# Attention with another table for its filler matmuls, part of it in the banks of the first network product

## The edit

`PLAN` gets other contents, with 17 starred words among its four query blocks; the steps at which the rotated halves are loaded, at which GpSimd applies the rotation and at which the second inverse sums are stored are moved to fit. No instruction is added or left out otherwise.

```diff
@@ -44,46 +44,46 @@
 ROW_GROUPS = P // PE_ROWS
 QK = (0, 2, 1, 3)
 GAPS = 2
-ROTATE_AT = (5, 6, 5, 6)
-ROPE_AT = (5, 6, 6, 6)
+ROTATE_AT = (5, 4, 6, 4)
+ROPE_AT = (5, 4, 6, 6)
 SUMS_AT = (6, 2)
-R_STORE_AT = (7, 2)
+R_STORE_AT = (7, 3)
 R_LOAD_AT = (7, 3)
 Y_AT = 7
 N_PAIRS = (2, 4, 8, 8)
 PLAN = (
-    (("sc:0", "pv0 t1:0"),
-     ("t1:1 t1:2", "sc:1 t1:3 t1:4"),
-     ("", "sc:2 t1:5 t1:6"),
-     ("r1 sc:3", ""),
-     ("t1:7 qk:0", "pv1 qk:2"),
-     ("v:0", "qk:1 qk:3"),
-     ("o t0:0", "r0"),
-     ("v:1 t0:1", "")),
-    (("sc:0 sc:1", ""),
-     ("sc:2 sc:3 sc:4", ""),
-     ("sc:5 pv0 r1", "t1:0 v:1"),
-     ("sc:6", ""),
-     ("sc:7 t1:1 qk:0 pv1", "qk:2"),
-     ("qk:1 qk:3", "o t0:0"),
-     ("t0:1 t0:2", ""),
-     ("r0 v:0 t0:3", "")),
-    (("sc:0 sc:1", "pv0 v:1 sc:2"),
+    (("sc:0", "sc:1* sc:2* pv0"),
      ("", "sc:3"),
-     ("t1:0 t1:1 t1:2 t1:3 r1", "sc:4"),
-     ("sc:5", ""),
-     ("sc:6", "sc:7"),
-     ("qk:0 pv1 qk:2 v:0", "t0:0 qk:1"),
-     ("t0:1", "t0:2 qk:3"),
-     ("t0:3 t0:4", "r0 o t0:5")),
-    (("sc:0", "pv0 v:0 v:1 t1:0 t1:1"),
-     ("t1:2", "sc:1"),
-     ("r1 t1:3", ""),
-     ("qk:0 t1:4", ""),
-     ("t1:5", "pv1 qk:2"),
-     ("t0:0 o t0:1 qk:1 t0:2", "qk:3"),
-     ("t0:3 t0:4", "r0 t0:5"),
-     ("t0:6 t0:7", "")),
+     ("t1:0 t1:1", ""),
+     ("r1", "t1:2* t1:3 t1:4"),
+     ("", "t1:5 t1:6* qk:0 qk:2 qk:1"),
+     ("", "t1:7 qk:3"),
+     ("pv1", "r0* v:0 v:1"),
+     ("", "t0:0 o* t0:1")),
+    (("", "sc:0 pv0* sc:1 sc:2* sc:3"),
+     ("t1:0", "sc:4"),
+     ("", "sc:5* r1 sc:6* sc:7"),
+     ("t1:1 qk:0", ""),
+     ("qk:2 qk:1", "qk:3"),
+     ("pv1 t0:0 o t0:1 t0:2", ""),
+     ("t0:3", "v:1"),
+     ("r0 v:0", "")),
+    (("sc:0", "sc:1 sc:2* pv0* sc:3"),
+     ("", "sc:4"),
+     ("", "sc:5"),
+     ("", "sc:6"),
+     ("r1 t1:0 t1:1", "sc:7 v:1* qk:0 t1:2"),
+     ("t1:3 qk:2", "qk:1 pv1* qk:3"),
+     ("t0:0", "o t0:1* t0:2 r0"),
+     ("t0:3 v:0 t0:4 t0:5", "")),
+    (("sc:0", "pv0 v:0 v:1* t1:0 t1:1"),
+     ("t1:2", "sc:1* t1:3 qk:0"),
+     ("t1:4", ""),
+     ("r1 qk:2", ""),
+     ("t1:5", "qk:1"),
+     ("", "pv1 t0:0 t0:1 t0:2 t0:3 qk:3 t0:4"),
+     ("t0:5 t0:6", "t0:7"),
+     ("r0", "o")),
 )
 S, SD = 8, 16
 E, I = 16, 64
```

## What the kernel has to compute

```python
def _forward(x, w_qkv, w_o, log_p, log_a, w1, b1, w2, b2):
    qkv = jnp.dot(x, w_qkv).reshape(Bx, Lx, 3, H, D)
    ...
    q = _apply_rope(q, cos, sin)
    k = _apply_rope(k, cos, sin)
    scores = jnp.einsum('bhid,bhjd->bhij', q, k) * scale
    ...
    kerple = -p * jnp.log1p(a * dist[None])
    attn_t = jnp.transpose(scores, (0, 2, 3, 1))
    ...
    combined = jnp.concatenate([attn_t, kerple_t], axis=-1)
    hdn = jax.nn.gelu(jnp.dot(combined, w1) + b1, approximate=False)
    refined = jnp.dot(hdn, w2) + b2
    refined = jnp.transpose(refined, (0, 3, 1, 2))
    scores = scores + kerple[None] + refined
    ...
    weights = jax.nn.softmax(scores, axis=-1)      # causal
    out = jnp.einsum('bhij,bhjd->bhid', weights, v)
    return jnp.dot(out, w_o)
...
xn = _layernorm(x, axis=-1)
x = x + _L0_attn_ref(xn, ...) + _L0_ffn_ref(xn, ...)
```

## Where the time went without the edit

| | before |
|---|---|
| time, median of 3 runs | 1835.85 us (1826.99 to 1841.83) |
| profiled execution, its own time | 1835.83 us |
| its span | 1834.0 us |
| TensorE matmul busy | 1616.9 us (88%) |
| VectorE busy | 1146.0 us (62%) |
| ScalarE busy | 1059.9 us (58%) |
| GpSimd busy | 521.0 us (28%) |

### Its profile

How to read it: one execution, slowest core, us unless ns; L and a number is a source line. 1 busy time by engine, 2 the same in 40 slices (tenths; PEclk the granted TensorE clock), 3 DMA queues, 4 the chain that set the end, 5 groups by cost and what they waited for, 6 DMA issues and landing times.

```text
span 1834.0 us, 55968 instructions
## 1 busy us (share of the span) xinstructions
PE 1616.9 (88%) x23504; PEld 908.3 (50%) x23504; DVE 1146.0 (62%) x2678; ACT 1059.9 (58%) x1953; POOL 521.0 (28%) x411
## 2 busy tenths in 40 slices
PE   4788888884799999998999899899989998998997
PEld 2233333223555555565466555655664565556545
DVE  5766666522566666666666666666666666666654
ACT  2778787860355645565564556456645645565564
POOL 0000000002334323422352343234323423433331
PEclk8899999986789999999999999999999999999999
DMA  3333333314556455636554654556365545645550
GB/s 90 131 110 110 110 109 110 104 64 137 139 180 183 111 161 178 180 105 175 181 147 118 183 177 129 167 165 184 109 178 184 149 113 173 189 128 169 156 172 18
DMA packets 235361, 260.25 MB, mean 142 GB/s; under 512 B 111976, under 2 KB 183272, under 8 KB 234984
## 3 DMA queue, kind: packets, MB, share of 16 engines
q1 hardware_dynamic: 231600, 256.14, 46.3%
q10 hardware_dynamic: 3512, 0.54, 0.2%
HBM read 130.52 MB, written 92.54 MB: 122 GB/s over the span
## 4 chain that ended last, share of the span: by engine, by line
PE 49%; ACT 11%; DVE 6%; issue 5%; DMA 2%; POOL 2%; SPq 1%; DVEq 0%; ACTq 0%; POOLq 0%
PE p_up L1475 14%; PE p_gap L1388 8%; PE p_gap L1411 6%; PE p_gap L1429 6%; PE p_gap L1372 5%; PE p_down L1454 5%; ACT pr L1188 4%; ACT hid L1199 4%; PE p_gap L1486 3%; DVE std L1221 3%; ACT L1199 2%; PE p_gap L1441 2%; DMA rsb<-r_scratch 2%; DVE pT L1278 1%; DVE pr L1303 1%
## 5 line engine op out<-in xcount | busy, mean ns | idle before, releaser
L1199 ACT ACTIVATE hid<-p_up,cols 128x160 f32<-128x160 f32 (+31 forms) x512 | 331.2, 698 | 459.4 <-PE p_up L1475 458.7
L1164 POOL TENSOR_TENSOR pr<-xa,ker_mask 128x32 f32<-128x32 f32 (+31 forms) x256 | 333.6, 1315 | 427.7 <-DMA xa<-s_scratch 329.0
L378 ACT ACTIVATE e_hid<-p_hid,b1c 128x1024 f32<-128x1024 f32 x256 | 268.9, 1113 | 85.5 <-PE p_hid L662 84.8
L1188 ACT ACTIVATE pr<-pr,nmx 128x80 f32<-128x80 f32 (+31 forms) x512 | 256.9, 504 | 98.6 <-DVE nmx L1303 98.5
L1221 DVE TENSOR_SCALAR std<-p_gap 128x512 f32<-128x512 f32 (+1 forms) x352 | 210.5, 638 | 154.8 <-PE p_gap L1388 151.6
L1278 DVE COPY pT<-p_gap 128x512 f32<-128x512 f32 x320 | 214.5, 688 | 96.5 <-PE p_gap L1411 92.2
L1388 PE MATMUL p_gap<-kk,raw 64*128 64x384 f32 (+3 forms) x1024 | 231.0, 483 | 46.6 <-DVE std L1221 23.1
L1411 PE MATMUL p_gap<-a_ident,pr 128*128 128x128 f32 x1280 | 194.8, 283 | 25.8 <-DVE std L1221 13.9
L1303 DVE CUSTOM_DVE_ANT_0 pr<-p_down,pr 128x80 f32<-128x80 f32 (+31 forms) x512 | 199.3, 427 | 28.9 <-PE p_down L1454 25.0
L1475 PE MATMUL p_up<-ker_rows,w_up 32*64 32x16 f32 (+31 forms) x4096 | 181.9, 410 | 32.7 <-ACT hid L1199 32.7
L1139 POOL TENSOR_TENSOR raw<-raw,rot 128x512 f32<-128x512 f32 x64 | 81.5, 1274 | 427.9 <-DMA rot<-raw_sin 427.9
(11 more groups left out here) (111 smaller groups left out, 1593.1 us busy)
## 6 DMA issues: line engine op xcount, KB each, us to landing
s_scratch<-std SPq DMA_DIRECT2D x112, 512.0 KB, 3.7
gs<-gT_scratch SPq DMA_DIRECT2D x128, 256.0 KB
rot<-raw_sin SPq DMA_DIRECT2D x256, 128.0 KB, 2.8
s_scratch<-std SPq DMA_DIRECT2D x64, 384.0 KB, 3.6
rsb<-r_scratch SPq DMA_DIRECT2D x128, 128.0 KB, 3.4
xa<-s_scratch SPq DMA_DIRECT2D x8, 512.0 KB, 5.3
xa<-s_scratch SPq DMA_DIRECT2D x8, 496.0 KB, 4.4
xa<-s_scratch SPq DMA_DIRECT2D x8, 480.0 KB, 4.6
```

The source lines that it names most:

```text
L378: nc.scalar.activation(hid[:, j % AB], p_hid[:, j % HB], ACT.Gelu, bias=b1c[:, ep:ep + 1])\
L1164: nc.gpsimd.tensor_tensor(pr[:, 2 * s:2 * s + 2, w], xa[:, s % RING, :, wx], ker_mask[:, :, wx], ALU.add)\
L1188: nc.scalar.activation(pr[:, t, keys(ib, t)], pr[:, t, keys(ib, t)], ACT.Exp, scale=-1.0, bias=nmx[:, t:t + 1], accum_out=sums[:, t:t + 1] ...
L1199: nc.scalar.activation(hid[:, t // 2 % 2, two, 0:n_keys], p_up[:, two, 0:n_keys], ACT.Gelu, bias=cols[:, 3:4]).then_inc(gelu_done, 1)
```

## Timing with the edit

Faster: a run takes 2.7% less time than it did.

| | before | after |
|---|---|---|
| time, median | 1831.42 us (4 runs) | 1782.39 us (4 runs, 1779.72 to 1786.65) |
| ratio | 1 | 0.9728, 95% interval 0.9675 to 0.9781 |
| profiled execution, its span | 1834.0 us | 1780.7 us |
| TensorE busy in attention, from 480 us on | 1250.15 us | 1222.92 us |
| TensorE idle in attention | 103.85 us | 77.78 us |

The change makes the kernel 49 us faster, 2.7%.

A forecast was written before the change was run, and what follows sets the result against it. The prediction took TensorE as the limit in attention, with only its 103.85 us of idle time to win. 1835.85 us - 24 won + 4 given back = about 1816 us; range 1792 to 1850 us in 8 of 10 cases.

The forecast's parts named there:

- Only TensorE's 103.85 us of idle time can be won: Attention from 480 us on: matmuls, their sizes and number stay, so only TensorE's 103.85 us idle there is winnable.
- its chain of waits: In attention, score matmuls alternate with evictions: 1.11 us, then 0.70, then 1.72 us.
- The side fills recover about half of the 48.3 us of waits behind VectorE's reads, 24 us: Attention: about 24 of a batch's 128 bank fills go to p_up's banks, recovering 24 us of 48.3 us waits.
- those five kinds of wait: TensorE waiting for VectorE's reads: 22.1 + 13.9 + 6.1 us behind score evictions, 3.5 + 2.7 us behind transposed copies.
- 4 us are given back: Attention: side units wait for their step's GELU, the next up for VectorE's reads; fewer units between some ups: 4 us.
- The way to the other side: Side reads queue in VectorE, next up waits 0.4 us longer on 104 steps: 42 us, 1854 us; slower by over 1%: 0.20.

## Looking back

### Why the prediction was wrong

The forecast was 1816 us, 20 us less than before; measured were 49 us less (ratio 0.9728), below the range's end of 1792 us. The direction was right, and so was the aim at TensorE's waits behind VectorE's reads. The bound on what can be won was wrong, and two terms were mis-sized.

**The main cause of the outcome.** With score pairs and other units in the banks of `p_up`, TensorE hardly waits for VectorE's evictions any more (42.1 us before, 4.1 us after), and in the new order these banks cost little waiting of their own (15 us). The two pay only together. The new table without its stars took 1873.7 us, 2.4% more than before; the old table with 22 bank fills of a batch starred took 1887.5 us, and with 17 of them 1848.8 us; the new table with its stars took 1782.4 us. In the new order the starred banks are thus worth 91 us. A part of the losses on the old table is a lower granted clock, but the finding does not hang on it: in batches at a clock of 1.00, 22 stars on the old table cost 3.0 us of a batch and 17 gained 1.0 us, while the stars in the new order gained 11.2 us. The seven score pairs of a batch and its ten single units share the gain: with the pairs alone the kernel took 1822.5 us and with the singles alone 1847.5 us, but in a batch at a clock of 1.00 they gave 5.5 and 5.4 us. The new order puts score pairs one behind another in place 1, where a GELU has just freed two banks of `p_up` at once, and follows starred units with others in the gap banks, behind which their reads by VectorE can end.

**"Only TensorE's 103.85 us of idle time can be won".** This step failed. The forecast put the change of busy time at nothing, since the matmuls stay the same. Attention's idle time fell by 26.1 us, and its busy time, for the same matmuls, by 27.2 us. The busy share of the rows held time in which only half of a pair was at work. A score pair is two halves of 64 rows that run beside each other; where VectorE frees the pair's two banks one after the other, 0.47 us apart, the second half starts 0.47 us later, and the pair is recorded with 1.37 us in place of 0.92 us, with no idle time between the halves. The forecast's own rows had the sign: its chain of waits has two pairs of the same shape, 1.11 and 1.72 us long. When TensorE waited for both banks ahead of a pair, with all else as before, the busy time of the score matmuls went from 231.0 to 194.1 us and the idle time before them from 46.6 to 89.3 us. The new order without stars makes the same point: it had the idle time of the kernel before (103.5 against 103.9 us), and its 35 us more of span were all busy time, most of it in the score matmuls (254.6 against 231.0 us). The Trainium skill, Perfetto Trace Analysis, Identifying the Most-Contended Engine, says that the busy share of matmuls is no good measure of how close TensorE is to its limit, because pipelined instructions look smaller in a trace. This case's traces agree with the warning, though here the busy time looked larger and not smaller: the same matmuls were busy for 1212, 1223, 1250 and 1286 us in attention, in four kernels that differ only in waits and order. The Trainium skill, TensorEngine Tiling (Array Packing), Key Properties, says that tiles of the array work independently and can load weights and multiply in parallel. The traces agree: a half alone takes 0.91 us and both together 0.92 us when their banks are free.

**"The side fills recover about half of the 48.3 us of waits behind VectorE's reads, 24 us".** Mis-sized. Of those five kinds of wait, the ones behind score evictions went from 42.1 to 4.1 us, and those behind transposed copies from 6.2 to 1.5 us. That is 43 us won, not 24; the other waits for gap banks grew by about 2 us, so some 40 us came back.

**"4 us are given back".** Mis-sized the other way: starred units wait 11.9 us for the GELU and `up` waits 3.1 us for their reads, 15 us in all, while the `up`'s own wait for the GELU stayed (32.7 and 31.6 us). The forecast also took 1.85 us of its chain for such a wait: that is two GELUs on ScalarE, during which TensorE stood idle for 0.50 us. With 40 us won and 15 us given back the idle part is about 25 us. That it lies near the 20 us of the forecast is luck, as the two misses cancel; the missing half is the busy time above. About 13 us of that is in the score matmuls (231.0 to 217.8 us). Where the other 14 us stand is open: no run isolates them. Some of it is clock, as TensorE's busy time fell by 10.1 us in the first batch (a clock of 0.93 before, 0.97 after) and by 3.1 and 3.5 us in the third and the seventh, at 1.00.

**The way to the other side.** The forecast's worst case was that `up` waits 0.4 us longer on each of 104 steps for reads in VectorE's in-order queue, 42 us. After the change this is 3.1 us in all. The danger is real in another order: on the old table with 22 bank fills of a batch starred, `up` waited 29.1 us for reads, and starred units waited 34.8 us for the GELU. The latter fell to 2.7 us, and the time from 1887.5 to 1848.8 us, when the stars of steps 1 and 5 were taken off, the steps whose GELU stands on ScalarE behind the eight exponentials of a finished half block. What is still lost against the kernel before seems to be clock: a batch at 1.00 takes 169.0 us there, against 170.0.

**What stays open.** The steps at which the rotated halves are loaded, the rotation is applied and the second inverse sums are stored were changed with the table and not tried by themselves. The comparison at a clock of 1.00 rests on one batch of each kernel. Why the starred kernels on the old table were granted less clock was not tried. What the order gives beside making room for the stars was not isolated: by itself it cost 4.2 us of a batch, and what of that cost remains once the stars are in is not shown.

### What to carry to other kernels

Where two matmuls that are meant to run side by side wait for two buffers that one engine frees in turn, the second starts later, and the profile books the whole as busy and not as a wait. Compare the recorded length of the same unit behind a wait and without one (here 1.37 and 0.92 us) before taking the idle time as all that can be won. Holding the first back until both buffers are free is no cure (it took 1.2% more); buffers that one read frees together are. A second pool of buffers and the order of work that uses it are one change: try either alone and both may look like losses. Before two variants are compared, compare the granted clock of the same stretch in both: by the batches at 1.00 it made up the whole of one loss here and about half of another. Borrow buffers where their owner has just finished with them, and leave enough other work between the borrower and the owner's return to cover the read.

### What the runs showed of the hardware that was not expected

TensorE's clock fell after a stretch whose single waits were all under 1 us. In the old table with 22 stars, in attention (columns as in the earlier trace rows):

```profile
1195.00:1200.00 5.00, 4.28 (x77) 2.09 (x75) 3.24 (x10) 2.47 (x4) 5.00 (x6) 1.00 0.50 117
1200.00:1205.00 5.00, 3.93 (x59) 1.98 (x44) 2.94 (x10) 4.05 (x17) 2.14 (x3) 1.00 0.96 317
1205.00:1210.00 5.00, 4.46 (x55) 1.60 (x52) 2.22 (x8) 2.21 (x5) 1.00 (x1) 0.50 0.67 231
1210.00:1215.00 5.00, 4.83 (x55) 3.35 (x55) 2.73 (x9) 0.00 (x0) 0.00 (x0) 0.50 0.28 97
```

The granted clock goes from 1.00 to 0.50, which is 1.2 GHz in place of 2.4, after a stretch in which the score pairs stood behind evictions for 0.72, 0.72 and 0.35 us; the first half of an `up`, 0.53 us at 1200 us (160 columns), takes 0.89 us at 1206 us (176 columns). From 1215 to 1220 us it is back at 0.97. The waits by themselves do not decide it: the kernel before has the same three waits of 0.72, 0.72 and 0.35 us between 1008 and 1017 us, at a clock of 1.00. Over the attention of the kernel with 22 stars the clock was 0.97, against 0.99 before and after the change, and by the batch at 1.00 (173.0 us against a mean of 176.0 over seven) this makes about half of its 57 us.
